# A two-layer decoder on one core: a new order for the work of the two batches after sampling, and a last stage in halves of 256 tokens

### What does this kernel compute?

```python
x = x + L0_attn(ln(x))      # k, v, q projections; decayed outer-product state; output projection
x = x + L0_xattn(ln(x))     # 16 heads, 5 sampled places each: gather of K and V by a computed offset
x = x + L0_ffn(ln(x))       # gate = softmax(x Wg), top 2 of 8 experts of 512, plus a shared expert
x = x + L1_attn(ln(x))      # q, k, v, u; silu; rotary cos/sin; non-causal linear attention; norm; u * out
x = x + L1_xattn(ln(x))     # 16 heads, dense softmax over 77 rows, causal mask; low-rank weights
x = x + L1_ffn(ln(x))       # below

def fp4_quant_dequant(x):   # blocks of 16
    scale = jnp.maximum(jnp.max(jnp.abs(xb), axis=-1, keepdims=True) / 6.0, 1e-12)
    q = _GRID[jnp.searchsorted(_MID, jnp.abs(xb / scale))] * jnp.sign(xb) * scale
def fp4_linear(x, w): return fp4_quant_dequant(x) @ fp4_quant_dequant(w).T
h = silu(fp4_linear(x, w_gate)) * fp4_linear(x, w_up)     # 352 hidden
y = fp4_linear(h, w_down)
```

### Which lines change?

One table per kind of step (`SETTLE_AT`, `READY_AT`, `ROTATIONS_AT`, `TAIL_AT`) now gives the position p at which each step is taken, by every engine; p is 0 to 33 in sampling, 34 to 90 in `experts(0)`, 91 to 147 in `experts(1)`, and 148 onwards behind them. Steps 31 to 48 of `tail(0)` stand at 148, together with steps 0 and 1 of `tail(1)`; its step 2, which reads the gathered rows, stands at 149. Steps 30 to 52 of `tail(1)` stand at 181 to 200. `ready` moves from slots 28 to 55 of `experts(0)` to positions 76 to 105; `settle(1)` from slots 0 to 26 of `experts(0)`, with a start in sampling, to slots up to 50; the last step of `settle(0)`, the scatter, from head 31 to slot 4 of `experts(0)`. The feed-forward net becomes two halves (steps 53 to 89 and 90 to 126) with projection, norm and quantisation for each half, one DVE operation of the quantisation per step; the batches have buffers of their own for it. `experts(0)` uses one PSUM bank for gate and one for up instead of two each. The four head weightings of the second batch that Pool did one at a time in sampling become one operation of `settle(1)`.

```diff
+        xq1, at = carve_late(0, [P, NT, D])
+        hq1, at = carve_late(at, [P, 2, FI])
+        hqT1, at = carve_late(at, [P, 2, 3, P])
+        qx1, at = carve_late(at, [P, 4, 2 * P])
+        qt1, at = carve_late(at, [P, 4, FI])
+        sg1, at = carve_late(at, [P, 2, FI])
+        hf1, at = carve_late(at, [P, 2, FI])
+        qamax1, at = carve_late(at, [P, 3, 76])
+        qx0 = xSlot.rearrange("p i t k -> p (i t k)").rearrange("p (i k) -> p i k", i=4)
+        xqs, hqs, hqTs, sgs, hfs = (xq, xq1), (hq, hq1), (hqT, hqT1), (sg, sg1), (hf, hf1)
+        quant_x, quant_h, quant_max = (qx0, qx1), (qt, qt1), (qamax, qamax1)
...
-        PREPARE, SETTLE, READY, TAIL = 10, 29, 20, 77
-        EARLY, LATE = 30, 29
+        PREPARE, SETTLE, READY = 10, 29, 20
+        CROSS, HALF, TILE_STEP = 30, (53, 90), 16
+        TAIL = 127
...
-        S_BANKS = ((4, 5), (0, 1, 2))
-        PT_BANKS = ((6,), (3, 4))
-        Y_BANKS = ((7,), (5, 6))
-        GU_BANKS = (((4, 5),), ((0, 1), (2, 3)))
-        HT_BANKS = ((6,), (4, 5))
-        DOWN_BANKS = ((7,), (6, 7))
-        XT_BANK = (7, 4)
-
-        G_BANKS = ((1, 2), (1,))
-        U_BANKS = ((4, 5), (2,))
-        XG_BANK = (6, 3)
+        S_BANKS = ((4, 5), (0, 1))
+        PT_BANKS = ((6,), (2,))
+        Y_BANKS = ((7,), (3,))
+        PROJ_BANK = ((6, 5), (4, 1))
+        XT_BANK = ((7, 7), (7, 0))
+        GU_BANKS = (((4, 5), (4, 5)), ((5, 6), (0, 1)))
+        HT_BANK = ((6, 6), (7, 2))
+        DOWN_BANK = ((7, 7), (4, 3))
+
+        G_BANKS = ((1,), (1,))
+        U_BANKS = ((2,), (2,))
+        XG_BANK = (3, 3)
...
-        def early_steps(s):
-
-            w, span = max(0, s - TILE_SLOT + 2), SLOTS_MOE - TILE_SLOT + 2
-            return range(w * EARLY // span, (max(0, s - TILE_SLOT + 3)) * EARLY // span)
-
-        def late_steps(k):
-
-            return range(*(min(TAIL, EARLY + j * (TAIL - EARLY) // LATE) for j in (k, k + 1)))
...
+        FIRST, PAIRED = 34, 32
+        MOE = (FIRST, FIRST + SLOTS_MOE)
+        LAST = FIRST + 2 * SLOTS_MOE
+        END = LAST + 160
+
+        PREPARE_AT = (2, 3, 3, 4, 5, 3, 7, 6, 11, 8)
+        HEADS_AT = ()
...
+        SETTLE_AT = (
+            (9, 13, 14, 14, 17, 16, 22, 18, 18, 18, 18, 20, 22, 22, 22, 22, 22, 24, 25, 25, 27, 29, 31, 32, 32, 32,
+             32, 32, 38),
+            (33, 38, 39, 42, 43, 43, 43, 48, 52, 54, 56, 59, 61, 64, 65, 66, 66, 67, 67, 68, 68, 69, 69, 70, 72, 76,
+             78, 84, 84))
...
+        ROTATIONS_AT = (54, 57, 66, 69, 70, 72, 73, 75, 87)
+        READY_AT = (76, 81, 87, 89, 91, 91, 91, 91, 96, 98, 98, 99, 99, 99, 99, 102, 102, 102, 102, 105)
+        TAIL_AT = (
+            (97, 97, 101, 101, 105, 107, 107, 107, 108, 108, 109, 112, 113, 114, 115, 117, 117, 118, 121, 121, 124,
...
+             125, 126, 126, 127, 127, 130, 133, 138, 144, 146, 148, 148, 148, 148, 148, 148, 148, 148,
+             148, 148, 148, 148, 148, 148, 148, 148, 148, 148, 150, 150, 153, 153, 156, 156, 157, 157,
+             157, 157, 157, 161, 164, 166, 168, 168, 170, 170, 171, 173, 175, 175, 175, 175, 177, 180,
...
+            (148, 148, 149, 152, 152, 154, 156, 159, 159, 159, 159, 159, 159, 160, 160, 160, 160, 161, 163, 163, 169,
+             170, 170, 172, 173, 174, 176, 176, 179, 181, 181, 181, 182, 183, 183, 185, 186, 186, 186,
...
+             198, 198, 198, 198, 198, 200, 200, 200, 201, 201, 209, 209, 212, 212, 212, 212, 215, 219,
+             220, 220, 222, 225, 225, 227, 227, 227, 231, 235, 236, 237, 238, 238, 238, 202, 202, 202,
+             202, 202, 202, 202, 202, 206, 206, 214, 215, 218, 218, 222, 222, 222, 223, 228, 228, 231,
+             236, 236, 236, 236, 238, 238, 238, 238, 238, 243, 246, 246, 247, 249, 251, 253))
...
+        SET_BANK = (3, 4)
+
+        def beside(p, head, prepare, settle, rotations, ready, tail):
+
+            for i in range(len(HEADS_AT)):
+                if HEADS_AT[i] == p:
+                    head(FIRST + i)
             for k in range(PREPARE):
-                if PREPARE_AT[k] == n:
+                if PREPARE_AT[k] == p:
                     prepare(1, k)
-            for k in range(SETTLE):
-                if SETTLE_FIRST[k] == n:
-                    settle(0, k)
-            for k in range(len(SETTLE_HALF)):
-                if SETTLE_HALF[k] == n:
-                    settle(1, k)
-
-        def beside_experts(s, settle, ready, rotations):
-
-            for k in range(len(SETTLE_AT)):
-                if SETTLE_AT[k] == s:
-                    settle(1, len(SETTLE_HALF) + k)
-            for k in range(len(ROTATIONS)):
-                if ROTATIONS[k] == s:
+            for b in range(B):
+                for k in range(SETTLE):
+                    if SETTLE_AT[b][k] == p:
+                        settle(b, k)
+            for k in range(len(ROTATIONS_AT)):
+                if ROTATIONS_AT[k] == p:
                     rotations(k)
             for k in range(READY):
-                if READY_AT[k] == s:
+                if READY_AT[k] == p:
                     ready(k)
-
-        def weighted_at(n):
-
-            return n + 11 if n < H // 2 else n + 11 if H <= n < H + 4 else None
+            for b in range(B):
+                for k in range(TAIL):
+                    if TAIL_AT[b][k] == p:
+                        tail(b, k)
...
-                elif k in (3, 24, 57):
-                    norm({3: 3, 24: 4, 57: 5}[k], b)
+                elif k in (3, 24):
+                    norm({3: 3, 24: 4}[k], b)
+                elif k in (HALF[0] + 2, HALF[1] + 2):
+                    h = HALF.index(k - 2)
+                    two = slice(2 * h, 2 * h + 2)
+                    pool.wait_ge(ln_moments[b], 6 + h)
+                    link(pool.tensor_scalar(varEps[:, b, two], moments[:, b, two, 1], EPS, None, ALU.add))
+                    pool.tensor_tensor(rstd[:, b, two], varEps[:, b, two], minusHalf[:, two],
+                                       ALU.pow).then_inc(ln_rstd[b], 1)
...
-                elif k == 59:
-
-                    for o in range(5):
-                        quantise_x(b, 0, o)
-                    for o in range(5):
-                        quantise_x(b, 0, 5 + o)
-                        quantise_x(b, 1, o)
-                elif k == 60:
-                    for o in range(5, 10):
-                        quantise_x(b, 1, o)
-                if k >= 63:
-                    c = k - 63
-                    if c % 2 == 1 and c // 2 < NT:
-                        t = c // 2
-                        u = b * NT + t
+                for h in range(2):
+                    two = range(2 * h, 2 * h + 2)
+                    at = k - HALF[h]
+                    if at == 1:
+                        dve.wait_ge(e_y, 2 * b + h + 1)
+                        dve.wait_ge(a_based, based(2, b))
+                        xb = x[:, b * NT + 2 * h:b * NT + 2 * h + 2, :]
+                        link(dve.tensor_tensor(xb, xb, bank[PROJ_BANK[b][h]][:, 2 * D * h:2 * D * h + 2 * D].rearrange(
+                            "p (t k) -> p t k", t=2), ALU.add))
+                        for t in two:
+                            ins = dve.bn_stats(stats[:, b, t, :], x[:, b * NT + t, :])
+                        link(ins)
+                        for t in two:
+                            ins = dve.bn_aggr(moments[:, b, t, :], stats[:, b, t, :])
+                        ins.then_inc(ln_moments[b], 1)
+                    elif at == 3:
+                        dve.wait_ge(ln_rstd[b], 6 + h)
+                        for t in two:
+                            ins = dve.tensor_scalar(xn[:, b * NT + t, :], x[:, b * NT + t, :], moments[:, b, t, 0:1],
+                                                    rstd[:, b, t:t + 1], ALU.subtract, ALU.mult)
+                        ins.then_inc(ln_xn[b], 1)
+                        dve.wait_ge(ln_xn[b], 6 + h)
+                    elif 4 <= at < 14:
+                        quantise_x(b, h, at - 4)
+                for t in range(NT):
+                    u, h = b * NT + t, t // 2
+                    o = k - HALF[h] - TILE_STEP - 5 * (t % 2) - 2
+                    if o == 0:
                         dve.wait_ge(f_silu, u + 1)
-                        ub = GU_BANKS[b][t % len(GU_BANKS[b])][1]
-                        dve.tensor_tensor(hf[:, u % 2, :], sg[:, u % 2, :], bank[ub][:, 0:FI],
+                        dve.tensor_tensor(hfs[b][:, t % 2, :], sgs[b][:, t % 2, :], bank[GU_BANKS[b][h][1]][:, 0:FI],
                                           ALU.mult).then_inc(f_h, 1)
                         dve.wait_ge(f_h, u + 1)
-                    if c % 2 == 1 and c // 2 <= NT:
-
-                        t = c // 2
-                        for o in range(5):
-                            if t >= 1:
-                                quantise_hidden(b, t - 1, 5 + o)
-                            if t < NT:
-                                quantise_hidden(b, t, o)
-                    if c % 2 == 1 and 0 <= (c - 7) // 2 < NT:
```

(202 more changed lines are left out.)

177 lines of the change are left out of this document (67 added, 110 removed), and 4 rows, old and new, of the table TAIL_AT.

### What does the profiler show before the change?

One profiled execution on the slowest core, in us unless ns is written; L12 is line 12 of the kernel. 1 busy time (PEld: TensorE's weight loads), 2 busy tenths in 40 slices (PEclk: granted clock), 3 DMA queues, 4 the chain that ended last, 5 costly groups with the idle time before them and its releaser, 6 DMA issues.

```text
span 485.9 us, 9683 instructions
## 1 busy us (share of the span) xinstructions
PE 353.2 (73%) x3875; PEld 284.1 (58%) x3875; DVE 305.6 (63%) x727; ACT 138.0 (28%) x284; POOL 94.0 (19%) x106
## 2 busy tenths in 40 slices
PE   6999797738737778879858999917766265896255
PEld 3658687638722568879457799705435144674134
DVE  5567789998875546973305235417524989385785
ACT  1210233212313034233202423404670111273121
POOL 4252102301236310500412021152010301000100
PEclk9976555556556798989979999977978575599585
DMA  8907445725218325852562676010000000000000
GB/s 236 289 2 188 130 127 170 187 89 161 63 46 324 109 71 179 307 169 77 193 230 87 199 246 217 23 44 0 1 1 0 0 1 7 16 1 1 1 1 22
DMA packets 26346, 51.22 MB, mean 105 GB/s; under 512 B 3403, under 2 KB 18092, under 8 KB 26302
## 3 DMA queue, kind: packets, MB, share of 16 engines
q1 hardware_dynamic: 25278, 48.50, 31.9%
q0 software_dynamic: 1024, 2.10, 1.3%
HBM read 44.92 MB, written 5.67 MB: 104 GB/s over the span
## 4 chain that ended last, share of the span: by engine, by line
PE 33%; DVE 24%; ACT 6%; issue 5%; POOL 4%; DMA 3%; SPq 1%; POOLq 0%; DVEq 0%; ACTq 0%
PE psum L1444 27%; PE psum L1859 2%; DMA xSlot<-xD 2%; PE psum L1874 2%; ACT shared L656 2%; POOL yGot L609 1%; DVE xn L911 1%; DVE scratch L957 1%; DVE stats L899 1%; DVE scratch L959 1%; DVE shared L950 1%; DVE hidden L1242 1%; DVE qamax L944 1%; DVE x L1258 1%; DVE shared L963 1%
## 5 line engine op out<-in xcount | busy, mean ns | idle before, releaser
L1444 PE MATMUL psum<-shared 78*128 78x32 bf16 (+2 forms) x2142 | 109.1, 207 | 46.5 <-DVE shared L1062 29.9
L1444 PEld LDWEIGHTS psum<-shared 78*128 78x128 bf16 (+1 forms) x2142 | 91.4, 118 | 54.3 <-DVE scratch L1071 25.8
L1444 PE MATMUL psum<-xgT,wR 128*128 128x128 f32 x480 | 63.9, 288 | 2.3 <-ACT xgT L656 1.6
L1242 DVE TENSOR_TENSOR hidden<-gSilu,psum 128x512 f32<-128x512 f32 x37 | 25.3, 686 | 60.2 <-PE psum L1444 58.7
L1444 PEld LDWEIGHTS psum<-xgT,wR 128*128 128x128 f32 x480 | 60.9, 205 | 3.2 <-issue 2.1
L526 POOL TENSOR_SCALAR varEps<-moments 128x4 f32<-128x4 f32 x14 | 3.6, 261 | 178.1 <-DVE moments L902 178.1
L704 ACT COPY shared<-psum 128x320 f32<-128x320 f32 x32 | 22.8, 739 | 44.8 <-DVE scratch L1071 44.5
L1444 PE MATMUL psum<-wR,hidden 128*128 128x128 f32 x240 | 32.6, 279 | 3.5 <-DVE hidden L1242 2.6
L656 ACT ACTIVATE shared<-psum 128x384 f32<-128x384 f32 (+2 forms) x68 | 24.8, 397 | 35.3 <-PE psum L1897 23.4
L760 ACT ACTIVATE gSilu<-psum 128x512 f32<-128x512 f32 x37 | 22.1, 597 | 37.4 <-PE psum L1444 32.2
L1444 PEld LDWEIGHTS psum<-wR,hidden 128*128 128x128 f32 x240 | 29.3, 192 | 5.1 <-DVE hidden L1242 3.6
(11 more groups left out here) (243 smaller groups left out, 583.0 us busy)
## 6 DMA issues: line engine op xcount, KB each, us to landing
wR<-in_wE SPq DMA_DIRECT2D x30, 768.0 KB, 4.5
shared<-placesD SPq DMA_DIRECT2D x32, 400.0 KB, 3.9
xD<-ySlot SPq DMA_DIRECT2D x2, 960.0 KB, 9.2
yD<-ySlot SPq DMA_DIRECT2D x30, 64.0 KB, 4.1
xSlot<-xD SPq DMA_DIRECT2D x6, 256.0 KB, 4.3
wS<-in_wS SPq DMA_DIRECT2D x1, 768.0 KB
x<-in_x SPq DMA_DIRECT2D x2, 256.0 KB, 3.3
out<-x SPq DMA_DIRECT2D x8, 64.0 KB, 1.6
```

The costliest lines, as they stand in the source:

```text
L1242: dve.tensor_tensor(h, gSilu[:, n % 2, :], u, ALU.mult).then_inc(m_h, 1)
L1444: return pe.matmul(o, lhsT, rhs, start=start, stop=stop)
```

### How fast was the old version?

| | before |
|---|---|
| time, median of 3 runs (range) | 483.01 us (481.34 to 484.01) |
| profiled execution, its time / its span | 487.71 / 485.9 us |
| PE / DVE / ACT / POOL busy | 353.2 / 305.6 / 138.0 / 94.0 us |
| chain that ended last | PE 33%, DVE 24%, ACT 6%, issue 5%, POOL 4%, DMA 3% of the span |
| mean granted TensorE clock | 0.767 of full speed |

### What was predicted before the run?

Behind the experts the prediction took the kernel before to be bound by the order of its chains, not by an engine. Its sum was 483 - 18 - 2 - 4 = 459 us, range 443 to 474.

### Did it help?

The kernel now needs 4.5% less time.

The changed kernel takes 461.48 us, median of 4 runs, against 482.99 us, also a median of 4: a ratio of 0.9548 (95% interval 0.9505 to 0.9592). The forecast was 459 us.

What follows compares the result with a forecast made beforehand.

Steps and rivals of the forecast that it cites:

- uncut gain of 24 to 30 us: Behind the experts: second batch's cross attention would start at 394 to 400 us instead of 424, 24 to 30 us less.
- DVE being 80% busy: Behind the experts: DVE filled to 80%, so about 47 us of its work before the second cross attention takes 58 us.
- cut of a third: Behind the experts: only two thirds of 24 to 30 us counted, 18 us, as a fixed order won't fit everywhere.
- The first batch's cross attention beside the second's gathers: Behind the experts: this attention, put ahead of the wait for gathered rows, wins some 10 of the gathers' 14 us.
- The packing of the two chains: Before the second cross attention: quantisation of one batch beside linear attention of the other, about 47 us DVE work in 58.
- The last stage in halves: The last 38 us, 27.1 of them DVE, lose perhaps 2 us by the halves.
- Ahead of the experts' end: Before 312 us: weight quantisation moves into the stretch where PE waits 10.3 us for sorted rows; 4 us gained.
- The way to the other side: Late scatters each bring a wait like the 10.3 us; finely dealt steps keep engines waiting: 490 us; slower 0.08.

### Why was the prediction right in its time, and where its steps were off?

The main cause: behind the experts (the stages `experts(0)` and `experts(1)`) the same work, about 80 us of DVE, is done with less idle time, because two cross attentions moved to places where the engines stood still. From the last result of the experts to the end of the second batch's cross attention it takes 113.5 us instead of 134.0 (115.9 in a second trace), and DVE's idle time there fell from 54 to 35 us. With both moves taken back and all else left changed, the kernel took 489.3 us against 464.2 us with them, both measured against the same 484.9 us of the kernel before. The moves therefore are worth 25 us, and the new positions of the early steps another 6. Together that is 31 us, and the kernel gained 21: the rest of the change costs about 10 us net. The traces show where: some 6 us behind the experts and 3 to 6 us in the two experts stages, less 2.6 us won at the start of the first of them.

The forecast of 459 us came out close in part by luck. Behind the experts its uncut gain of 24 to 30 us meets the 25 us of the two moves, but it rested on DVE being 80% busy, which DVE was not, and left out the overlap of the second attention, which is there. Its cut of a third meets the some 6 us that are lost there, for which it had another reason. The costs in the experts stages it put at nothing, and it undersized what is won ahead of them; these two nearly cancel.

- **The first batch's cross attention beside the second's gathers: right in its mechanism, 10 us forecast.** Put back behind the gathered rows, it costs 15 us (479.4 for 464.2). The wait for the rows, 9.8 us before and absent after, comes back with 9.6 us, so 10 us was the right size for the wait itself. A second wait of 7.6 us appears where DVE waits for ScalarE in the second batch's linear attention; the kernel before has none like it, so this part belongs to the new order of the other steps. That the second batch starts earlier was no part of it: it takes up its rows at 331.1 us, before it was 328.3.
- **The packing of the two chains: the total was right, the place wrong.** The prediction let DVE be 80% busy with the two chains, and the second cross attention start behind them at 394 to 400 us and take its 24 us alone. DVE reached 66% between 329 and 373 us and 72% between 373 and 422. The attention started at 377.5 us and ended at 421.9, running 44 us beside the first batch's feed-forward net. That overlap, which the prediction did not have, is worth 8 us: with it alone taken back the kernel took 472.3 us. For the whole stage 18 us were forecast, after a cut of one third for an order that doesn't fit everywhere, and 20.5 and 18.1 us measured in two traces. That the cut hit the sum was luck.
- **The costs in the new order were left out.** Without either overlap, the changed kernel is slower than the one before by 0.9%. Its second cross attention, alone, takes 31.1 us instead of 25.5. The likely reason is that it has two PSUM banks for scores instead of three and one for the turned probabilities instead of two; this was argued from the traces and not tried alone. The Trainium skill, page Perfetto Trace Analysis, section Matmuls, says that independent matmul groups should rotate through different banks so that one's evacuation runs beside the next one's matmuls; the 5.6 us agree with it, without proving it. The two experts stages together take 167.7 to 170.4 us in the changed kernel and its variants instead of 164.5. They take 169.8 with the early steps at their old positions, so those steps are not the reason; it may be that the first of these stages now has one bank each for gate and up, or the new positions of the first batch's tail in the second; neither was tried.
- **The last stage in halves: 2 us forecast, nothing measured.** From the end of the second cross attention to the end of the kernel it takes 38.4 us after and 38 before, with 28.1 and 27.1 us of DVE work.
- **Ahead of the experts' end: 4 us forecast, 5.5 and 3.4 measured in two traces, for another reason.** The prediction saw the gain in the quantisation of the weights, moved to the stretch between the two experts stages, where it let PE wait 10.3 us for sorted rows and kept that wait. The 10.3 us were the transfer; PE stood 4.7 us of it, and after the change none. All the same, from the second batch's shared expert to its first sorted tile that stretch was 17.2 us and is 19.1 now. The gain is there already when the first experts stage starts, at 138.9 instead of 147.6 us. With the early steps at their old positions that start was at 145.0 us and the kernel took 470.5 us, 6.3 more. What gave the other 2.6 us (145.0 instead of 147.6) was not tried. A likely reason for the 6 us is that some of these steps had stood in the sampling, where DVE was busy 37.1 of 40 us between 60 and 100 us. From 60 to 136 us DVE is now busy 66.7 us instead of 69.0, and PE gets 1,712 matmuls through instead of 1,544.
- **The way to the other side did not come about.** It was that the late scatters each bring a wait like the 10.3 us one. PE waits for sorted rows nowhere in the changed kernel. The scatters did put the first batch's gathers behind them on Pool: the last of these starts 16.7 us after the second experts stage began (241.2 for 224.5 us), where it was 11.8 us (244.95 for 233.15). DVE now waits 6.1 us for these rows, which it did not do before; but with the scatters back at their old places it waits 8.9 us, so they are not the cause. The engines wait for each other less than before, but the margin was narrow: the quantisation of the first batch in blocks, started later, alone takes 15.6 of the 20.7 us away (479.8 us against 464.2 with it dealt step by step and 484.9 before).

The Trainium skill's page DMA: Bandwidth & Descriptors, rules for kernel authors, advises to issue a transfer early, compute, and wait for it late. The gathers are such a case, and this case agrees: they are issued as long behind the end of the experts as before (2.6 and 2.8 us), but 16 score tiles of the other batch, where there were three, are now ahead of the wait, and 9.8 us of waiting vanish.

### What carries over to other kernels?

Where engines run in written order and two independent chains share them, look for the waits of one chain that stand ahead of ready work of the other: having 15.8 us of DVE work in the stretch of a 10 us wait, instead of 2.9, was worth 10 us by that wait alone, and 15 us by the time of the kernel without it. A stage that nobody overlaps (24 us of attention with 17 us of DVE) can be put beside another chain; that was worth 8 us here. How that chain is dealt out then matters: with its quantisation in blocks, taken later, the kernel was 15.6 us slower. Price what the new order takes away as well, buffers and banks above all, by timing one stage alone in both kernels.

### What did the runs show that was not expected?

- The two reorderings don't share the idle time. Within the scatter they add up: 8 and 15 us singly, 25 together.
- Dealing the first batch's quantisation in blocks, and so later, costs 15.6 us although DVE's work from the experts' end to the second attention's end stays at about 81 us in 130: the price is in who waits for whom.
- The gains of single moves add up to more than the kernel gained. The 10 us between them are what the new order costs elsewhere, in the two experts stages and in the second attention.
